# A relation layer's weighted one-hots built from column numbers in PSUM

## The edit

One PSUM bank gets a copy of the column numbers 0 to 127, once. A batch's `S` is then built by eight instructions of 128 columns, one per step, each of which compares the PSUM copy with the edge's column and multiplies by its weight, instead of by two instructions of 1024 columns over the whole batch, both of whose operands lie in SBUF. The wait between the comparison and the multiplication goes. Nothing else changes.

```diff
@@ relation_edges
+        p_col = ctx.enter_context(nc.psum_tensor(name + "pcol", [P, 512], F32))
...
                     nc.vector.tensor_copy(stage[:, u % 2, :, :], t["edges"][:, span(b * G, G), :]).then_inc(staged, 1)
-                    dve.wait_ge(staged, b * 2 + 1)
+                    dve.wait_ge(staged, b + 1)
                     freed(dve, sum_done, (b - 1) * 4)
-                    wide = [P, G, P]
-                    nc.vector.tensor_tensor(S[:, u % 2, :, :], stage[:, u % 2, :, LOC].unsqueeze(2).to_broadcast(wide),
-                                            t["col_no"][:, :].unsqueeze(1).to_broadcast(wide), ALU.is_equal).then_inc(staged, 1)
-                    dve.wait_ge(staged, b * 2 + 2)
-                    nc.vector.tensor_tensor(S[:, u % 2, :, :], S[:, u % 2, :, :], stage[:, u % 2, :, W1].unsqueeze(2).to_broadcast(wide),
-                                            ALU.mult).then_inc(made, 1)
+                    for g in range(G):
+                        last = nc.vector.tensor_scalar(S[:, u % 2, g, :], p_col[:, 0:P], stage[:, u % 2, g, LOC:LOC + 1],
+                                                       stage[:, u % 2, g, W1:W1 + 1], ALU.is_equal, ALU.mult)
+                    last.then_inc(made, 1)
...
+                nc.vector.tensor_copy(p_col[:, 0:P], t["col_no"][:, :]).then_inc(zeroed, 1)
+                dve.wait_ge(zeroed, 1)
                 one_hot(0, 0)
```

More of the change, by code:

```diff
@@ L846, in _ @@
                 look_up(0, 1)
+                nc.vector.tensor_copy(p_col[:, 0:P], t["col_no"][:, :]).then_inc(zeroed, 1)
+                dve.wait_ge(zeroed, 1)
                 one_hot(0, 0)
                 nc.vector.memset(t["agg"][:, :, :], 0.0).then_inc(zeroed, 1)
-                dve.wait_ge(zeroed, 1)
+                dve.wait_ge(zeroed, 2)
                 batches(dve, batch, U)
@@ L852, in _ @@
                 nc.vector.scalar_tensor_tensor(t["x"][:, :, :], t["agg"][:, :, 0:F], 0.0, t["x"][:, :, :], ALU.max, ALU.add).then_inc(zeroed, 1)
-                dve.wait_ge(zeroed, 2)
+                dve.wait_ge(zeroed, 3)
             @block.tensor
```

## What the kernel has to compute

```python
# h: [6250, 256], weight: [16, 256, 256], norm = edge_weight1: [100000, 1]
all_msg = jnp.einsum('nf,rfo->rno', h, weight)
msg = all_msg[rel_type, src] * norm
all_gate = jnp.einsum('nf,rf->rn', h, gate_weight[..., 0])
gate = jax.nn.sigmoid(all_gate[rel_type, src])[:, None]
msg = msg * gate
agg = jax.ops.segment_sum(msg, dst, num_segments=n_nodes)
return jax.nn.relu(agg)
```

## The kernel as it stood

| | before |
|---|---|
| median of 3 runs (lowest to highest) | 6363.52 us (6362.42 to 6369.39) |
| the profiled execution: its own time, its span | 6360.82 us, 6359.0 us |
| TensorE matmul busy | 4158.8 us (65%) |
| VectorE busy | 3951.9 us (62%) |
| GpSimd busy | 3773.2 us (59%) |
| ScalarE busy | 2031.7 us (32%) |
| mean traffic of the DMA engines | 121 GB/s |

### Its profile

The page is one execution under the profiler, slowest core; times in us unless marked ns, Lnnn a source line. Parts: engine busy times, 40 slices in busy tenths (PEclk is TensorE's granted clock), DMA queues, the critical chain, the costliest instruction groups (busy, mean ns, idle before and its releaser), DMA issues. The chain is left out here.

```text
span 6359.0 us, 88176 instructions
## 1 busy us (share of the span) xinstructions
PE 4158.8 (65%) x13609; PEld 2650.1 (42%) x13610; DVE 3951.9 (62%) x13629; ACT 2031.7 (32%) x5887; POOL 3773.2 (59%) x3386
## 2 busy tenths in 40 slices
PE   1645454555509999789888854666666257777774
PEld 0544444444404444333333333444444135555553
DVE  2444444444452222466666677888888879999998
ACT  0322222222202222100000024555555157666663
POOL 2488888888820000377777724777777027777773
PEclk9877777777759999855555567787888587777777
DMA  5767676766673444333333322444444135555553
GB/s 188 167 103 106 103 106 103 106 105 103 103 210 132 145 145 145 124 101 101 101 101 101 101 59 86 112 111 111 111 112 111 54 96 161 157 156 157 161 156 113
DMA packets 492510, 766.84 MB, mean 121 GB/s; under 512 B 69206, under 2 KB 383980, under 8 KB 492262
## 3 DMA queue, kind: packets, MB, share of 16 engines
q0 software_dynamic: 240736, 445.53, 33.1%
q1 hardware_dynamic: 251606, 319.83, 15.6%
HBM read 505.58 MB, written 265.39 MB: 121 GB/s over the span
## 5 line engine op out<-in xcount | busy, mean ns | idle before, releaser
L963 POOL DMA_INDIRECT a_rows<-head_table,a_index x1664 | 1596.7, 960 | 544.9 <-issue 379.3
L732 POOL DMA_INDIRECT sums<-e_sums,e_index x832 | 1309.7, 1574 | 420.4 <-DMA sums<-e_sums,e_index 170.8
L801 POOL DMA_INDIRECT e_rows<-msg_table,e_index x832 | 828.9, 996 | 1088.5 <-DVE e_index L812 836.2
L1286 PE MATMUL a_psum<-a_rows,a_S 128*128 128x272 f32 (+1 forms) x3328 | 1195.9, 518 | 78.1 <-DVE agg L1181 75.9
L864 PE MATMUL e_psum<-e_rows,e_S 128*128 128x256 f32 x1664 | 948.2, 680 | 148.9 <-DMA e_rows<-msg_table,e_index 98.2
L1286 PEld LDWEIGHTS a_psum<-a_rows,a_S 128*128 128x128 f32 x3328 | 806.5, 258 | 290.9 <-DVE agg L1181 122.8
L694 PE MATMUL e_psm<-e_M,e_S 128*128 128x128 f32 x1664 | 384.3, 424 | 758.9 <-DVE e_unused L671 758.9
L1181 DVE TENSOR_TENSOR agg<-agg,a_psum 128x128 f32 (+2 forms) x3328 | 801.1, 284 | 98.8 <-PE a_psum L1286 66.1
L864 PEld LDWEIGHTS e_psum<-e_rows,e_S 128*128 128x128 f32 x1664 | 402.0, 298 | 695.1 <-DMA e_rows<-msg_table,e_index 348.6
L694 PEld LDWEIGHTS e_psm<-e_M,e_S 128*128 128x128 f32 x1664 | 357.0, 326 | 799.4 <-issue 773.1
L608 PE MATMUL n_pm<-agg,n_hT 128*128 128x512 f32 x1568 | 687.3, 596 | 0.0
(11 more groups left out here) (208 smaller groups left out, 5487.6 us busy)
## 6 DMA issues: line engine op xcount, KB each, us to landing
msg_table<-n_msg SPq DMA_DIRECT2D x49, 2048.0 KB, 7.5
e_srow<-src_step SPq DMA_DIRECT2D x104, 512.0 KB
a_loc_row<-loc_step SPq DMA_DIRECT2D x104, 512.0 KB
a_rows<-head_table,a_index POOLq DMA_INDIRECT x1664
sums<-n_zero SPq DMA_DIRECT2D x4, 6400.0 KB, 41.1
f_part<-sums SPq DMA_DIRECT2D x28, 896.0 KB
sums<-e_sums,e_index POOLq DMA_INDIRECT x832
e_rows<-msg_table,e_index POOLq DMA_INDIRECT x832, 2.7
```

The lines of the kernel that those rows point to most:

```text
L732: nc.gpsimd.indirect_dma_start(t["sums"][k][:, :], bass.IndirectOffsetOnAxis(ap=index[:, u, g:g + 1], axis=0), sums[:, u, g, :], None, com ...
L801: nc.gpsimd.indirect_dma_start(rows[:, u, g, :], None, t["msg_table"][:, :], bass.IndirectOffsetOnAxis(ap=index[:, u, g:g + 1], axis=0)).t ...
L963: nc.gpsimd.indirect_dma_start(rows[:, u, g, 0:F + H], None, t["head_table"][:, :], bass.IndirectOffsetOnAxis(ap=index[:, u, g:g + 1], axi ...
L1286: nc.tensor.matmul(p_sum[g % 4][:, 0:WL], S[:, u, g, :], rows[:, u, g, 0:WL], start=True, stop=True).then_inc(s["sum_done"], 1)
```

## On the chip

The kernel now needs 0.73% more time.

| | before | after |
|---|---|---|
| median (lowest to highest) | 6364.27 us (6362.42 to 6369.39) | 6411.64 us (6407.92 to 6414.85) |
| ratio, 95% interval | | 1.0073 (1.0061 to 1.0085) |
| span of the profiled execution | 6359.0 us | 6409.0 us |

The change made the kernel 47 us slower. The relation stage did what was forecast. These are its groups after, the lines of the earlier trace rows with the new instruction added; the columns are the same.

What follows compares the result with a forecast made beforehand. The prediction took GpSimd's issuing of gathers to bound the relation stage. From 6363.5 us it took off 38 us for held gathers, with under 1 us for the copy, giving 6325 us, between 6316 and 6345.

Steps and rivals of the forecast that it cites:

- What bounds the relation stage: Relation stage: GpSimd issuing 832 gathers sets its length, 1080 us; VectorE's own build time is off the path.
- The held gathers: Relation stage: wide instructions with two SBUF operands hold gathers until their end; removing them saves 38 us, 0.37 us per batch.
- The duration of the new instructions: Relation stage, VectorE: about 0.24 us per new instruction, 1.9 us against 2.5 us; the shorter build itself worth nothing.
- TensorE has to follow: Relation stage: TensorE, busy 948.2 us, fits into 1040 us with little slack, which may give back a few us.
- The sum: Whole kernel: 6363.5 us less 38 us for the held gathers gives 6325 us.
- The way in which I said it might end slower: Relation stage: new instructions hold GpSimd as one 1.9 us block, about 0.9 us lost per batch, 6419 us; slower, chance 0.06.

## Afterwards

### Why the prediction was wrong

**The main cause of the outcome.** The kernel got 47 us slower, 6364.3 to 6411.6 us, because the loop of the fourth layer, which the diff does not touch, went from 1073.6 to 1177.6 us between its first and last wide multiplication; that is more than the 42 us that the changed stage gained. VectorE's program had become 66 instructions longer ahead of it, and at its new place the loop fetches its own instructions again in its turns: 126 instruction packets in that loop instead of 12, and waits of up to 4.5 us of VectorE at the jump back, in each of the two that were looked at with an instruction packet in it. Two runs show it from both sides. Adding 66 idle VectorE instructions to the kernel before, and nothing else, made it 6459.8 us, with 1175.3 us for that loop. Adding 190 idle ones to the changed kernel between the two attention layers, which puts the fourth layer's loop back in its old place modulo 256, made it 6314.4 us, with 1076.0 us and 12 packets.

**What bounds the relation stage: right.** I said that GpSimd's issuing of 832 gathers sets it and that VectorE's own time is off the path. VectorE's build of a batch got slower, not faster, and the stage still got shorter, from 1081.1 to 1038.9 us.

**The held gathers: right in mechanism, and nearly in size.** I said that gathers were held by the wide instructions with two SBUF operands, that the new ones would hold none, and that this was worth 38 us; the stage gave 42.2 us, and the mean gather went from 996 to 946 ns. Most of the 4 us between lie in the free gather, which I took at 0.950 us and which has a median of 0.946, times 832. Read gather by gather, the trace before has 100 gathers of 1.0 us or more beside the 103 comparisons between 2640 and 3700 us; each ended 0.80 to 0.84 us behind its comparison, and together they took 41 us more than free ones. The 102 gathers that start under the wide multiplication took at most 0.97 us, so of the two wide instructions only the comparison cost time here. That it is the second SBUF operand and not the length is shown by the fourth layer before the change: under a multiplication of 2.27 us with one operand in SBUF and one in PSUM, 141 gathers took 0.94 to 0.95 us. With the same new instructions reading the column numbers from SBUF instead of PSUM, the stage took 1044.4 us. The Trainium skill ("SBUF — State Buffer", section "Who interferes with whom") says that VectorE with two SBUF inputs contends with a GpSimd instruction that reads SBUF, and that with at most one input there it does not, outside the modes that use two ports. The trace agrees in the gathers under the wide comparisons, 1.15 and 1.87 us instead of 0.95, and in those 141. With one SBUF tensor operand in the short instructions gathers still took up to 1.094 us; no run here shows whether they ran in such a mode.

**The duration of the new instructions: mis-sized, without effect.** I took 0.24 us for each new instruction and 1.9 us per batch, from the additions that also read PSUM; eight took 2.64 us, 0.33 us each, against 2.45 us for the two they replace, and 2.14 us when they read SBUF. VectorE is busy 132 of 200 us in that stage instead of 123, off the path.

**TensorE has to follow: right.** I said that TensorE would fit into the shorter stage, with little slack. It was busy 924.2 us in a stage of 1039 us, at a granted clock of 0.50 to 0.59, and GpSimd waited 1.2 us for it.

**The sum: this is the step that failed.** "6363.5 - 38 = 6325 us" takes the rest of the kernel as it was, and it had no term for the layers behind the change. Their instructions are the same and take the same time, but their place in VectorE's program is not. The third layer's loop won 8.7 us by it and the fourth layer's lost 104.0; with -42.2 for the relation stage and -3.0 between, that is the +50 us of the profiled runs. The way in which I said it might end slower, GpSimd held by the new instructions at 6419 us, did not happen; that its figure lies near the measured 6411.6 us is chance.

**Why the same refetching costs 9 us in one layer and 104 in the other.** Before the change the third layer's loop fetched 126 packets too, and VectorE waited 61 us at its jump back between 3900 and 4890 us. But VectorE is busy about 87 of 100 us there. Without the refetching it waits 87 us for ScalarE at the same instruction, with it 24 us for ScalarE on top of the 61: the stall fills time that was idle anyway. In the fourth layer VectorE is busy 93 of 100 us, nothing takes up the stall, and all other engines wait with it.

**What stays open.** The rule for the place. With 170 instructions more than in the kernel before, both loops refetch, in the changed and in the unchanged kernel alike, and I had expected neither to. With 256 more than in the changed kernel, both loops behave as in it. So a period of 256 instructions fits, and so would one of 128; three places out of 256 are too few for the bounds. The Trainium skill ("Runtime: NRT & Kernel Launch", section "Instruction fetch mechanics") states that a taken jump whose target is outside the current window of two 256-instruction blocks stops the engine until the block is fetched. The stalls at the jump back and the 126 packets agree with it; a count of blocks from the compiled program predicted the loops of the unchanged kernel with 66 more and of the changed kernel with 256 more, and missed both kernels at 170.

### What to carry to other kernels

A change of instruction count on one engine can move every loop behind it, and a loop body of 324 or 348 VectorE instructions ran here with or without refetching by its place alone, worth 104 us in 6364. So compare the untouched stages too, count the instruction packets by stage and not over the page, and look for waits at the jump back that nothing explains; then judge a change at an equal place. Here that is -42 us at the same place (6454.6 to 6412.9 us, with 170 idle instructions added to the one kernel and 104 to the other), where the plain comparison says +47. A gain in a stage whose GpSimd issues gathers can come from VectorE instructions that are off the path: here those with one SBUF tensor operand or none let the gathers through, or nearly so, and a comparison with two held almost one gather each.

### What the runs showed of the hardware

- 66 VectorE instructions that do nothing but increment a semaphore cost 92 us (6368.2 to 6459.8 us) by moving the loops behind them, and 190 of them at another place won 97 us (6411.6 to 6314.4).
- The refetching takes 115 more instruction packets of 8 KB (126 instead of 11) in a loop of 24 turns, nearly 5 per turn.
- A gather of GpSimd beside a VectorE comparison of 1.23 us with both operands in SBUF ended 0.80 to 0.84 us behind it and took up to 1.97 us; beside a VectorE multiplication of 2.27 us with one operand in SBUF and one in PSUM it took 0.94 to 0.95 us, 141 times out of 141.
- A VectorE instruction that compares and multiplies 128 columns was issued every 0.33 us with its input in PSUM, and every 0.27 us with it in SBUF.
